# Updates between passes in four staggered parts, with the accumulator cleared in pieces by ScalarE

## The edit

An update is cut at columns 0, 30, 60, 80 and 98 instead of 0, 49 and 98. A bank holds 10 columns, or 8 in the last one; there are ten banks as before. VectorE's order is staggered: after it has centred a part it computes the variance of the part before it and divides the one before that. ScalarE clears the columns of `acc` that belong to a bank as soon as that bank is turned, by an activation that copies a zero; Pool's memset is gone. The update "last" stores its output in four parts, and the one row that is a partial partition (columns below 54) in two.

```diff
-            PARTS = 2
-            cuts = [T * i // PARTS for i in range(PARTS + 1)]
+            cuts = [0, 3 * PER_BANK, 6 * PER_BANK, 8 * PER_BANK, T]
+            PARTS = len(cuts) - 1
...
-                        if not first:
-                            pool.wait_ge(acc_turned, len(tiles))
-                            pool.memset(acc[:, :], 0.0)
...
+                    def centre(part):
...
+                        step(dve.tensor_reduce(total, xs, AX.X, ALU.add))
+                        step(dve.tensor_scalar(mean, total, 1.0 / D, None, ALU.mult))
+                        dve.tensor_tensor(hs, xs, mean.unsqueeze(2).to_broadcast([Q, c1 - c0, D]), ALU.subtract)\
+                            .then_inc(centred, 1)
+
+                    def spread(part):
...
+                        dve.wait_ge(squared, part + 1)
+                        step(dve.tensor_reduce(var, scratch[:, c0:c1, :], AX.X, ALU.add))
+                        dve.tensor_scalar(var, var, 1.0 / D, LN_EPS, ALU.mult, ALU.add).then_inc(var_ready, 1)
+
+                    def divide(part):
...
+                        dve.wait_ge(std_ready, part + 1)
+                        step(dve.reciprocal(inverse, std))
+                        dve.scalar_tensor_tensor(hs, hs, 0.0, inverse.unsqueeze(2).to_broadcast([Q, c1 - c0, D]),
+                                                 ALU.max, ALU.mult).then_inc(rows_ready, 1)
+
                     for part in range(PARTS):
+                        if not first:
+                            for i, (t0, _t1) in enumerate(tiles):
+                                if cuts[part] <= t0 < cuts[part + 1]:
+                                    add(i)
+                        if not norm:
                             dve.sem_inc(rows_ready, 1)
+                            continue
+                        centre(part)
+                        if part >= 1:
+                            spread(part - 1)
+                        if part >= 2:
+                            divide(part - 2)
                     if norm:
+                        divide(PARTS - 2)
+                        spread(PARTS - 1)
+                        divide(PARTS - 1)
...
+                        def clear(i):
+                            t0, t1 = tiles[i]
+                            act.wait_ge(acc_turned, i + 1)
+                            act.activation(acc[:, 0:NP].rearrange("d (p t) -> d p t", t=T)[:, :, t0:t1],
+                                           zero[:, 0:1].unsqueeze(2).to_broadcast([D, Q, t1 - t0]), ACT.Copy)
...
+                        if not first:
+                            act.activation(acc[:, NP:ACC], zero[:, 0:1].to_broadcast([D, ACC - NP]), ACT.Copy)
+                        for part in range(PARTS):
+                            c0, c1 = cuts[part], cuts[part + 1]
+                            if not first:
+                                for i, (t0, _t1) in enumerate(tiles):
+                                    if c0 <= t0 < c1:
+                                        clear(i)
+                            if norm:
+                                act.wait_ge(centred, part + 1)
+                                act.activation(scratch[:, c0:c1, :], h_sb[:, c0:c1, :], ACT.Square)\
+                                    .then_inc(squared, 1)
+                                if part >= 1:
+                                    root(part - 1)
+                        if norm:
+                            root(PARTS - 1)
```

More of the change, by code:

```diff
@@ L113, in gnn_kernel @@
         acc = sb("acc", [D, ACC])
+        zero = sb("zero", [D, 1])
         iota_now = sb("iota_now", [P, WINDOW])
@@ L196, in _ @@
                     pool.memset(acc[:, :], 0.0).then_inc(const_ready, 1)
+                    pool.memset(zero[:, :], 0.0).then_inc(const_ready, 1)
                     pool.memset(degree[:, :], 0.0).then_inc(const_ready, 1)
@@ L339, in _ @@
                             if g == 0:
-                                dve.wait_ge(const_ready, 7)
+                                dve.wait_ge(const_ready, 8)
                             step(dve.tensor_tensor(code, apart, from_end, ALU.mult))
@@ L397, in update @@
         def update(kind, first=False):
-            PARTS = 2
-            cuts = [T * i // PARTS for i in range(PARTS + 1)]
+            cuts = [0, 3 * PER_BANK, 6 * PER_BANK, 8 * PER_BANK, T]
+            PARTS = len(cuts) - 1
             tiles = [(t, min(t + PER_BANK, cuts[i + 1])) for i in range(PARTS)
                      for t in range(cuts[i], cuts[i + 1], PER_BANK)]
+            parts_out = sum(2 + (c < LAST_T) for c in cuts[:-1])
             norm = kind != "hop" and kind != "last"
@@ L447, in _ @@
                                                       x_sb[:, :, :], ALU.mult, ALU.add))
-                    i = 0
-                    for part in range(PARTS):
[L450 to L477, removed]
-                            dve.sem_inc(rows_ready, 1)
@@ L479, in _ @@
-                    if norm:
[L480 to L495, removed]
@@ L497, in update, with add @@
-                if norm:
+                    def add(i):
+                        t0, t1 = tiles[i]
+                        new = banks[4 + i % 4][0:Q, 0:(t1 - t0) * D].rearrange("p (t d) -> p t d", d=D)
+                        xs = x_sb[:, t0:t1, :]
+                        dve.wait_ge(acc_turned, i + 1)
+                        if kind == "project":
+                            step(dve.tensor_tensor(scratch[:, t0:t1, :], new, bias_sb[0:Q, :].unsqueeze(1)
+                                                   .to_broadcast([Q, t1 - t0, D]), ALU.add))
+                            dve.sem_inc(acc_used, 1)
+                            step(dve.scalar_tensor_tensor(xs, scratch[:, t0:t1, :], 0.0, xs,
+                                                          ALU.max, ALU.add))
+                        elif kind == "hop":
+                            step(dve.tensor_copy(h_sb[:, t0:t1, :], new))
+                            dve.sem_inc(acc_used, 1)
+                        else:
+                            step(dve.tensor_tensor(xs, new, xs, ALU.add))
+                            dve.sem_inc(acc_used, 1)
@@ new lines, in centre @@
+                    def centre(part):
+                        c0, c1 = cuts[part], cuts[part + 1]
+                        xs, hs = x_sb[:, c0:c1, :], h_sb[:, c0:c1, :]
+                        total, mean, _var = (stats[:, k, c0:c1] for k in range(3))
+                        step(dve.tensor_reduce(total, xs, AX.X, ALU.add))
+                        step(dve.tensor_scalar(mean, total, 1.0 / D, None, ALU.mult))
+                        dve.tensor_tensor(hs, xs, mean.unsqueeze(2).to_broadcast([Q, c1 - c0, D]), ALU.subtract)\
+                            .then_inc(centred, 1)
@@ new lines, in spread @@
+                    def spread(part):
+                        c0, c1 = cuts[part], cuts[part + 1]
+                        var = stats[:, 2, c0:c1]
+                        dve.wait_ge(squared, part + 1)
+                        step(dve.tensor_reduce(var, scratch[:, c0:c1, :], AX.X, ALU.add))
+                        dve.tensor_scalar(var, var, 1.0 / D, LN_EPS, ALU.mult, ALU.add).then_inc(var_ready, 1)
+                    def divide(part):
+                        c0, c1 = cuts[part], cuts[part + 1]
+                        hs = h_sb[:, c0:c1, :]
+                        std, inverse, _var = (stats[:, k, c0:c1] for k in range(3))
+                        dve.wait_ge(std_ready, part + 1)
+                        step(dve.reciprocal(inverse, std))
+                        dve.scalar_tensor_tensor(hs, hs, 0.0, inverse.unsqueeze(2).to_broadcast([Q, c1 - c0, D]),
+                                                 ALU.max, ALU.mult).then_inc(rows_ready, 1)
@@ L498, in _ @@
+                    if norm:
+                        divide(PARTS - 2)
+                        spread(PARTS - 1)
+                        divide(PARTS - 1)
+                if norm or kind == "hop":
                     @block.scalar
                     def _(act):
[L500 to L504, removed]
@@ L505, in _, with root @@
-                        for part in range(PARTS):
+                        def clear(i):
+                            t0, t1 = tiles[i]
+                            act.wait_ge(acc_turned, i + 1)
+                            act.activation(acc[:, 0:NP].rearrange("d (p t) -> d p t", t=T)[:, :, t0:t1],
+                                           zero[:, 0:1].unsqueeze(2).to_broadcast([D, Q, t1 - t0]), ACT.Copy)
+                        def root(part):
                             c0, c1 = cuts[part], cuts[part + 1]
@@ L522, in _ @@
                             c1 = min(c1, LAST_T)
-                            sp.dma_start(out[LAST_P * T:N, :].rearrange("(p t) d -> p t d", p=1)
-                                         [:, c0:c1, :], x_sb[LAST_P:LAST_P + 1, c0:c1, :]).then_inc(rows_stored, 16)
```

(6 more changed lines are left out.)

## What the kernel has to compute

```python
N = 12500                                    # w, b: 48x48 and 48
h = relu(layernorm(x)); x = x + relu(edge_sum(weight * (h @ w)[src]) + b)   # "project"
h = relu(layernorm(x)); x = x + edge_sum(weight * h[src])                   # "add"
h = relu(layernorm(x))
h = edge_sum(weight * h[src])                                               # "hop"
x = x + edge_sum(weight * h[src])                                           # "add"
h = relu(layernorm(x)); x = x + (1 + eps) * h + edge_sum(relu(h[src] + edge_attr))  # "last"
```

## Baseline

| what | us |
| --- | --- |
| median of 3 runs (range) | 11839.71 (11837.02 to 11844.82) |
| the profiled execution's own time | 11835.06 |
| its span in the trace | 11833.3 |
| update "first": first VectorE instruction to the end of the last divide | 111.49 to 133.84 |
| update "project": first matmul to first instruction of the next pass | 3066.12 to 3144.47 |
| update "add": the same | 4638.87 to 4683.63 |
| update "hop": the same | 6178.20 to 6202.00 |
| second update "add": the same | 7695.95 to 7740.68 |
| update "last": first VectorE instruction to the end of the span | 11812.44 to 11833.3 |

### Profiler output for the unedited kernel

How to read it: one execution, slowest core, us unless ns; L and a number is a source line. 1 busy time by engine, 2 the same in 40 slices (tenths; PEclk the granted TensorE clock), 3 DMA queues, 4 the chain that set the end, 5 groups by cost and what they waited for, 6 DMA issues and landing times. The chain is left out here.

```text
span 11833.3 us, 235137 instructions
## 1 busy us (share of the span) xinstructions
PE 9192.3 (78%) x83878; PEld 6853.1 (58%) x83878; DVE 4052.4 (34%) x17774; ACT 2205.5 (19%) x5620; POOL 7766.5 (66%) x8150
## 2 busy tenths in 40 slices
PE   5999999999899998999989999944444444444444
PEld 4999999999666665666666666622222222222222
DVE  7777777777422222222222222221111111111111
ACT  3555555555100000000000000000000000000000
POOL 3444444444477776777777777767777777777776
PEclk7999999999899998999999999955555555555555
DMA  2444444444598887888879889811111111111111
GB/s 100 157 157 153 151 157 157 154 157 150 179 296 296 295 296 231 296 296 295 296 244 303 296 296 296 264 43 40 39 40 39 40 39 40 39 40 39 40 39 40
DMA packets 1141811, 1929.36 MB, mean 163 GB/s; under 512 B 164004, under 2 KB 1119859, under 8 KB 1121068
## 3 DMA queue, kind: packets, MB, share of 16 engines
q1 hardware_dynamic: 880501, 1717.33, 41.6%
q0 software_dynamic: 259872, 200.52, 8.6%
q10 hardware_dynamic: 790, 2.55, 0.1%
HBM read 1500.59 MB, written 419.16 MB: 162 GB/s over the span
## 5 line engine op out<-in xcount | busy, mean ns | idle before, releaser
L573 POOL DMA_INDIRECT rows<-h_rows,src_idx x7968 | 7558.5, 949 | 3172.8 <-issue 2296.7
L744 PE MATMUL bank<-arena,h_sb 128*48 128x224 f32 x21168 | 4081.8, 353 | 87.3 <-DMA arena<-dense 87.3
L744 PEld LDWEIGHTS bank<-arena,h_sb 128*48 128x48 f32 x21168 | 2577.7, 123 | 1435.1 <-DMA arena<-dense 87.8
L623 DVE TENSOR_TENSOR acc<-acc,bank 48x64 f32 x996 | 213.3, 214 | 6276.3 <-PE bank L610 6029.6
L596 PE MATMUL bank<-rows,ident 128*128 128x384 f32 x808 | 663.4, 925 | 1961.9 <-DMA rows<-h_rows,src_idx 1939.7
L1013 ACT ACTIVATE arena<-bank 128x392 f32<-128x392 f32 x2016 | 1636.4, 931 | 1202.0 <-PE bank L999 1197.9
L584 DVE TENSOR_SCALAR select<-iota_now,dst_w 128x64 f32<-128x64 f32 x7968 | 1694.7, 311 | 109.9 <-issue 79.3
L610 PEld LDWEIGHTS bank<-select,rows 128*48 128x48 f32 x15936 | 1222.1, 147 | 831.7 <-issue 753.5
L1023 PE MATMUL bank<-arena,h_sb 128*48 128x56 f32 x28224 | 1592.4, 216 | 0.5 <-DVE acc L1035 0.4
L610 PE MATMUL bank<-select,rows 128*48 128x64 f32 x15936 | 1320.3, 249 | 319.7 <-ACT rows L648 271.5
L1023 PEld LDWEIGHTS bank<-arena,h_sb 128*48 128x48 f32 x28224 | 1475.5, 125 | 87.6 <-issue 6.4
(11 more groups left out here) (116 smaller groups left out, 1199.4 us busy)
## 6 DMA issues: line engine op xcount, KB each, us to landing
arena<-dense SPq DMA_DIRECT2D x1512, 784.0 KB
dense<-arena SPq DMA_DIRECT2D x144, 2744.0 KB
rows<-h_rows,src_idx POOLq DMA_INDIRECT x7968
arena<-edge_attr SPq DMA_DIRECT2D x402, 192.0 KB, 2.5
h_rows<-h_sb SPq DMA_DIRECT2D x10, 1176.0 KB
x_sb<-x ACTq DMA_DIRECT2D x1, 2058.0 KB
out<-x_sb SPq DMA_DIRECT2D x2, 1029.0 KB
arena<-dst SPq DMA_DIRECT2D x3, 512.0 KB
```

The source lines that it names most:

```text
L573: pool.indirect_dma_start(rows[:, r, j, :], None, h_dram[:, :], bass.IndirectOffsetOnAxis(ap=src_idx[:, r, j:j + 1], axis=0),).then_inc(ga ...
L623: dve.tensor_tensor(window, window, banks[r % 2 if two_banks else r][0:D, 0:WINDOW], ALU.add).then_inc(added, 1)
L744: last = pe.matmul(banks[4][0:D, 0:WIDE], h_sb[:, b * LOW + l, :], piece[:, l, :, :], start=(b == 0 and l == 0), stop=(b == PIECES - 1 and ...
```

## Timing with the edit

The edit hardly moved the run time (-0.32%).

| | before | after |
| --- | --- | --- |
| median of 7 runs each, us (range) | 11838.26 (11836.35 to 11844.82) | 11799.78 (11794.07 to 11803.79) |
| ratio after to before, 95% interval | | 0.9968 (0.9958 to 0.9978) |
| profiled execution, us | 11835.06 | 11799.53 |
| its span, us | 11833.3 | 11797.8 |

The kernel is 38.5 us faster by the medians, and the profiled span is 35.5 us shorter. Where the time went is seen by cutting both traces at the ends of the updates. An update is counted from TensorE's first matmul in it to ScalarE's first instruction of the next pass; "last" from VectorE's first instruction to the end.

What follows compares the result with a forecast made beforehand. Nothing overlaps an update with the passes around it, so what updates shed comes off the total: minus 15 in "project", 12 in the adds, 7 in "hop", 2 in "last", minus 36 together, 11804 us, range 11793 to 11822.

Steps and rivals of the forecast that it cites:

- The update "project": Tail from TensorE's last bank to the next pass falls from 30 to 15 us: minus 15 us.
- The count by columns: In "project", VectorE's norm work left behind the last bank, at 2.61 us for 49 columns: 11 us.
- VectorE locked out while Pool writes: Small operation behind the last bank takes 6.56 us instead of 0.19, ending with Pool's memset; without the memset this goes.
- The adds: Lock of about 6 us goes, last store shorter, more small operations cost 2 to 3: minus 6 each, minus 12 together.
- The hop: Pool's memset holds the next pass; with ScalarE clearing behind TensorE, stores end near 16 us with the barrier: minus 7.
- the clearing by ScalarE: In "hop", 0.92 ns an element: 1.4 us per bank of 1280 elements, 14 us for ten, ending near 15 us.
- The way to slower: ScalarE's strided clears cost some 6 us a bank and outlast every update: about 11905 us; slower given 0.04.
- "First" and "last": The update "first" stays unchanged; "last" ends on smaller stores: minus 2 us.
- The sum: All updates' savings together: minus 36 us, giving 11804 us.

## Afterwards

### Why the prediction was right

**The main cause.** About 18 of the 38.5 us are one wait taken away: in three updates a 0.19 us VectorE tensor_scalar behind the last bank couldn't run beside Pool's 10.6 us memset and stood there for 6.0 to 6.4 us. Two runs show it from both sides. With ScalarE clearing in place of Pool and nothing else changed, the kernel took 23.7 us less and the operation 0.19 us; with the memset kept and only the form of that operation changed, it took 18.3 us less. Each of these two differences is known to some 12 us either way from the times of the whole kernel; the sizes rest on the updates in the traces, where the second run is 6.3 us shorter in "project" and 5.9 in each add. The rest is, by the update times in the traces:

- about 9 us in "project" from the four parts: with the wait gone in both, two halves take 72.0 us and four parts 63.4; 1.8 of it is the smaller last store, and the rest VectorE's work that no longer stands behind the last bank;
- 7.4 us in the hop, 5.5 from ScalarE clearing behind TensorE (18.3 us with ScalarE's clears and two halves, 23.8 with the memset), and 1.9 from the smaller last store;
- 1.2 us in "last".

**The update "project".** The prediction had a tail of 15 us behind the last bank instead of 30, made of 11 us of VectorE and about 4 from divide to next pass. Measured: 15.4 us, 11.6 and 3.8. The count by columns (2.61 us for 49) held to within 0.6. The forecast said that VectorE worked for 24.8 us of the tail before; 6.4 of these were the wait.

**VectorE locked out while Pool writes.** The forecast took this step from one row, an operation of 0.19 us that lasted 6.56 and ended with the memset, and it held for the time. As it was worded it was too wide: in the kernel before, VectorE's reduce (2.60 us) and its additions behind the last bank already ran beside the memset. With the memset kept and tensor_scalar replaced, reduce, scalar_tensor_tensor, tensor_tensor and reciprocal all took their usual time within it. The Trainium skill (SBUF — State Buffer, section Who interferes with whom) says that VectorE and GpSimd share one pair of memory ports under an exclusive lock, and that copy, cast and tensor_scalar can ask for it in their two-port modes while reduces don't. The traces agree: with four parts and the memset kept, a tensor_scalar waited 7.6 us beside the memset, and a reduce just ahead of it took its 1.05 us. No run shows by itself that the tensor_scalar was in such a mode. The same section says that an operation with two inputs in SBUF contends only with a GpSimd operation that reads. The runs agree there too, at 0.18 to 0.21 us for scalar_tensor_tensor under a memset that only writes.

**The adds.** The prediction was minus 6 each, all from the lock, with a shorter store and more small operations about even. Measured: minus 6.1. With ScalarE clearing and two halves an add took 38.75 us, with four parts 38.64, so in the adds the four parts are worth nothing. VectorE is busy 30.3 of the 33.4 us from the first bank to its last divide, and finer cutting moves none of this work off it. Its busy time grew by 1.8 us with the greater number of operations, where 2 to 3 were forecast, and the smaller last store gave 1.8 back.

**The hop.** The prediction was minus 7, measured minus 7.4. The term that was mis-sized is the clearing by ScalarE: 1.28 us a bank and 11.7 us for ten, not 1.4 and 14. It ended 13.2 us after the first matmul instead of near 15. This changed nothing, since the last store ends the hop, at 16.4 us where about 16 was forecast.

**The way to slower.** This was that ScalarE's writes to a strided target would cost some 6 us a bank and outlast each update. It didn't happen. ScalarE's clears in the changed kernel, by shape, with the least, median and greatest duration in ns:

```profile
L515 ACT ACTIVATE acc<-zero x40: 1059/1280/1299, 3078.2 to 7695.8; 48x1280 f32<-48x1280 f32 x36, 48x1024 f32<-48x1024 f32 x4
```

From 1024 to 1280 elements the time grows by some 0.22 us, so one more element costs about 0.86 ns; with its fixed part the clear costs 1.0 ns an element. ScalarE's eviction of 128x392 elements, from which the 2.4 ns came, took 931 ns in the kernel before. The eviction writes single elements 224 bytes apart, and the clear runs of ten that lie side by side. The Trainium skill (Advanced Engine Details and Errata, section SBUF Cachelines) has lines of 16 bytes and a penalty where each access falls on another one. The two durations agree with it. That the line is the reason was not tested: the two also differ in what they read, a bank there and a single zero here.

**"First" and "last".** "First" was called unchanged and grew by 0.5 us: it had no memset to lose, its twice as many short operations end VectorE's work 2.3 us later, and the smaller last store gives 1.8 back. "Last" was called minus 2 and gave 1.2.

**The sum.** Minus 36 was forecast; the updates account for minus 35.4 in the traces, and the medians differ by 38.5. The 3 us between these were traced to no cause; single passes differ by up to 7 us between the two traces.

### What to carry to other kernels

A short operation that is many times longer than its twins, and ends with another engine's, is a wait and not work. Look for it behind the last thing that a stage waits for, before cutting that stage finer: here the finer cut met the same wait earlier, and while it lasted the cut brought 7.5 us in "project" and cost 0.6 in each add, against 8.7 and nothing lost with the wait gone. Changing the form of the waiting operation cost 0.02 us an operation and took away the same wait as moving the other engine's work did; only the hop needed the move. Staggering paid where VectorE was kept waiting by TensorE until late, as in "project", and not where VectorE was itself the bound, as in the adds.

### What the runs showed of the hardware that was not expected

- Which form VectorE's operation has decides whether a Pool memset stops it: tensor_scalar on 128x18 took 7.78 us within a memset, scalar_tensor_tensor on the same data 0.18 us.
- Reciprocal on 128x30 from memory to memory took 0.33 us both within Pool's memset and without it.
- From the end of VectorE's last divide to the next pass it takes 3.8 us with a last store of 432 KB and 5.6 us with one of 1176 KB, so most of it didn't shrink with the store.
